# Ten fields by one-hot lookup, gathers field by field over whole blocks, and a last block in halves with plain float32 layers

**Profiler page.** The page is one execution under the profiler, slowest core; times in us unless marked ns, Lnnn a source line. Parts: engine busy times, 40 slices in busy tenths (PEclk is TensorE's granted clock), DMA queues, the critical chain, the costliest instruction groups (busy, mean ns, idle before and its releaser), DMA issues.

```text
span 405.3 us, 14215 instructions
## 1 busy us (share of the span) xinstructions
PE 321.7 (79%) x6049; PEld 297.7 (73%) x6049; DVE 220.4 (54%) x684; ACT 135.6 (33%) x265; POOL 276.2 (68%) x292
## 2 busy tenths in 40 slices
PE   0566669859999799895999599996999699968556
PEld 0456568748988689885988499885988589858456
DVE  1799558914595637734395526835395527702123
ACT  2254323224233524341433324341434324332202
POOL 5777777777777777777777777777777777771000
PEclk9999989998999989996999979996999889996958
DMA  7966824682267115631257115641357115320320
GB/s 206 208 199 171 225 61 115 138 202 59 56 133 200 54 52 115 195 77 52 65 136 188 52 52 113 192 89 52 64 146 177 52 52 117 108 55 21 52 57 1
DMA packets 41518, 44.15 MB, mean 109 GB/s; under 512 B 29268, under 2 KB 34396, under 8 KB 40494
## 3 DMA queue, kind: packets, MB, share of 16 engines
q1 hardware_dynamic: 32278, 24.91, 25.8%
q0 software_dynamic: 9216, 18.89, 17.4%
HBM read 38.12 MB, written 5.65 MB: 108 GB/s over the span
## 4 chain that ended last, share of the span: by engine, by line
POOL 49%; issue 18%; PE 16%; DVE 7%; DMA 5%; SPq 2%; ACT 1%; POOLq 0%; ACTq 0%; DVEq 0%
POOL rows L259 49%; PE ps_o L286 5%; DVE onehot L619 4%; PE ps_g L311 3%; PE ps_m L325 3%; DMA h<-small_tables 3%; DVE tbl_lo L610 2%; DMA rows<-tables,idx 2%; SPq L213 2%; PE ps_t L297 2%; PE ps_o L369 1%; DMA x<-interaction_scratch 1%; PE ps_m L352 1%; PE ps_t L369 1%; PE ps_g L382 1%
## 5 line engine op out<-in xcount | busy, mean ns | idle before, releaser
L259 POOL DMA_INDIRECT rows<-tables,idx x288 | 276.0, 958 | 90.2 <-issue 86.3
L619 DVE TENSOR_SCALAR onehot<-oh_ids,rownum 125x256 fp32r<-125x256 int32 x512 | 159.6, 384 | 103.6 <-PE ps_o L286 66.7
L286 PE MATMUL ps_o<-onehot,tbl_hi 125*128 125x256 f32 x512 | 139.8, 307 | 31.6 <-DMA ident<-identity 14.9
L286 PE MATMUL ps_o<-onehot,tbl_lo 125*128 125x256 f32 x512 | 134.1, 296 | 0.4 <-issue 0.4
L286 PEld LDWEIGHTS ps_o<-onehot,tbl_hi 125*128 125x128 f32 x512 | 104.9, 205 | 39.0 <-DMA ident<-identity 14.9
L286 PEld LDWEIGHTS ps_o<-onehot,tbl_lo 125*128 125x128 f32 x512 | 105.2, 205 | 0.6 <-issue 0.6
L486 ACT ACTIVATE emb<-ps_o 128x256 f32<-128x256 f32 x64 | 38.4, 717 | 84.4 <-PE ps_o L286 84.4
L297 PE MATMUL ps_t<-ident,rows 128*128 128x128 f32 x288 | 46.3, 292 | 23.3 <-DMA rows<-tables,idx 23.2
L311 PE MATMUL ps_g<-emb 128*32 128x27 f32 x4096 | 54.9, 198 | 12.2 <-issue 5.9
L495 ACT ACTIVATE emb<-ps_t 128x512 f32<-128x512 f32 (+1 forms) x80 | 50.9, 664 | 37.2 <-PE ps_t L297 36.7
L311 PEld LDWEIGHTS ps_g<-emb 128*32 128x32 f32 x4096 | 46.3, 112 | 23.1 <-issue 16.0
(11 more groups left out here) (53 smaller groups left out, 211.8 us busy)
## 6 DMA issues: line engine op xcount, KB each, us to landing
oh_ids<-onehot_ids SPq DMA_DIRECT2D x8, 896.0 KB
rows<-tables,idx POOLq DMA_INDIRECT x288
interaction_scratch<-inter SPq DMA_DIRECT2D x32, 91.0 KB
x<-interaction_scratch SPq DMA_DIRECT2D x24, 117.0 KB
interaction_scratch<-inter SPq DMA_DIRECT2D x32, 81.2 KB
x<-small_tables SPq DMA_DIRECT2D x4, 448.0 KB
h<-small_tables SPq DMA_DIRECT2D x4, 448.0 KB
dense<-dense_t SPq DMA_DIRECT2D x8, 128.0 KB
```

Of the source, the lines that this page charges most:

```text
L259: pool.indirect_dma_start(rows[h][:, k, :], None, tables[k], bass.IndirectOffsetOnAxis(ap=idx[:, NG * (2 * i + h) + k:NG * (2 * i + h) + k ...
L286: mm = pe.matmul(o, tbl[p][:, k, c, :], onehot[k % 2][:, c, :], start=(c + p == 0), stop=(c == TCHUNKS - 1 and p == 1))
L619: op = nc.vector.tensor_scalar(onehot[k % 2][:, c, :], oh_ids[:, k, :], rownum[:, c:c + 1], None, ALU.is_equal)
```

**Timings so far.**

| what | before |
|---|---|
| time, median of 3 runs | 406.42 us (405.59 to 407.51) |
| span of the profiled execution | 405.3 us |
| mean granted TensorE clock | 0.929 of full speed |
| PE busy | 321.7 us (79%) |
| POOL busy | 276.2 us (68%), 288 indirect DMAs |
| DVE busy | 220.4 us (54%) |
| ACT busy | 135.6 us (33%) |
| chain that ended last | POOL 49%, issue 18%, PE 16%, DVE 7%, DMA 5% |

**Reference program.**

```python
e = stack([tbl_f[ids[:, f]] for f in range(26)], axis=1)      # (2048, 26, 128) float32
combined = concatenate([dense[:, None, :], e], axis=1)        # (2048, 27, 128)
inter = einsum('bfd,bgd->bfg', combined, combined)
z = concatenate([dense, inter[:, iu, ju]], axis=1)            # 351 pairs above the diagonal
h = concatenate([z, dense], axis=1)                           # (2048, 607)
h = maximum(h @ W_top1 + b_top1, 0)                           # 512 wide
h = maximum(h @ W_top2 + b_top2, 0)                           # 256 wide
y = h @ W_top3                                                # (2048, 1)
```

**Patch.**

- Fields 21 and 22 join the looked-up fields: 10 are looked up and 16 gathered.
- A gather now takes one field for 128 of a block's 256 samples, and a group is 4 gathers, two fields over the whole block. The rows lie in a ring of 7 groups. In the last block a group is 4 fields of one half.
- `emb` is one buffer for the whole block; all four gram banks of a block run one after the other at its end. Loops are written out.
- The one-hot matrices are made and released in half fields (4 parts of 4 chunks), from ids in 16 bits. Tables are staged through 4 buffers in place of 2.
- The last block's grams run half by half, each with a scratch region and loads of its own, and its layers are single float32 products, with float32 weights loaded anew into `emb`.

The core of the diff:

```diff
-ONEHOT = [3, 7, 9, 10, 11, 13, 15, 17]
+ONEHOT = [3, 7, 9, 10, 11, 13, 15, 17, 21, 22]
...
-        oh_ids = sb("oh_ids", [TPART, NO, BLOCK], i32)
-        rows = [sb(f"rows{h}", [128, NG, DIM]) for h in range(2)]
-
-
-        EW = HALF * FEATURES
-        emb = [sb(f"emb{h}", [128, EW + 32 - FEATURES]) for h in range(2)]
+        rownum = sb("rownum", [128, TCHUNKS])
+        idx = sb("idx", [128, BLOCKS * GROUPS * 4], i32)
+        oh_ids = sb("oh_ids", [128, 2, NO // 2, BLOCK], i16)
+        rows = sb("rows", [128, RING, 4, DIM])
+        emb = sb("emb", [128, EW])
         tbl = [sb(f"tbl_{p}", [TPART, NO, TCHUNKS, DIM], f32r) for p in ("hi", "lo")]
-        onehot = [sb(f"onehot{s}", [TPART, TCHUNKS, BLOCK], f32r) for s in range(2)]
+        onehot = sb("onehot", [TPART, PARTS, PCH, BLOCK], f32r)
...
+        inter_flat = inter[:, :, :].rearrange("p g t -> p (g t)")
+        stage = [x[:, :, :].rearrange("p c b -> p (c b)"), h1[:, :, :].rearrange("p c b -> p (c b)"),
+                 inter_flat[:, 0:1024], inter_flat[:, 1024:2048]]
...
+        def store_last(eng, h, b, quads):
+            f0, f1 = BANDS[b]
+            g0, g1 = f0 + 1, f1 + SHIFTS
+            for j in quads:
+                e = HALF * h + QROWS * j
+                eng.dma_start(last_scratch[f0:f1, g0:g1, e:e + QROWS],
+                              inter[QROWS * j + f0:QROWS * j + f1, g0:g1, QROWS * h:QROWS * (h + 1)]
+                              ).then_inc(last_stored[h][b], 16)
+        def load_last_x(eng, h, c):
+            b = (PAIR_F * (c + 1) - 1) // BANDS[0][1]
+            for k in range(b + 1):
+                eng.wait_ge(last_stored[h][k], 16 * QUADS)
+            src = bass.AP(tensor=last_scratch.tensor,
+                          offset=(PAIR_F * c * (WRAP + 1) + 1) * BLOCK + HALF * h,
+                          ap=[[BLOCK, SHIFTS], [(WRAP + 1) * BLOCK, PAIR_F], [1, HALF]])
+            eng.dma_start(x[0:PAIR_ROWS, c, HALF * h:HALF * (h + 1)], src
...
+            load_stage(2)
+            load_stage(3)
             load_dense(0)
+            load_oh_ids(0, 1)
             for dst, src in ((w3s, w3), (b1s, b1), (b2s, b2)):
                 sp.dma_start(dst[:, :], src).then_inc(w3_biases_loaded, 16)
-            for n in range(2, len(items)):
-                if n == NO:
-                    next_dense(0)
-                if n == NO + 1:
-                    next_oh_ids(0)
+            for n in range(NS, 9):
                 load_stage(n)
-            sp.wait_ge(stage_split, len(items))
-            turn_interactions(0)
-            with sp.Fori(1, BLOCKS - 1) as i:
-                next_block_loads(i)
-                turn_interactions(i)
-            turn_interactions(BLOCKS - 1)
+            next_oh_ids(0, 0)
+            next_dense(0)
+            for n in range(9, ITEMS):
+                load_stage(n)
+            next_oh_ids(0, 1)
+            for i in range(1, BLOCKS):
...
+            sp.wait_ge(x_split, XCHUNKS * LAST)
+            sp.dma_start(x[:, PAIR_CHUNKS, :], dense_x[LAST]).then_inc(x_loaded[PAIR_CHUNKS], 16)
+            sp.wait_ge(gram_copied, 2 * (BANKS * LAST + 2))
+            for b in range(2):
+                store_last(sp, 0, b, range(QUADS))
+            sp.wait_ge(transposed, GROUPS * LAST + 2)
+            sp.dma_start(w1_last[0:112, 0:PAIR_CHUNKS, :], w1_pairs[0:112]).then_inc(w_last_loaded, 16)
+            sp.dma_start(w1_last[112:PAIR_ROWS, 0:PAIR_CHUNKS, :], w1_pairs[112:PAIR_ROWS]
+                         ).then_inc(w_last_loaded, 16)
+            sp.dma_start(w1_last[:, PAIR_CHUNKS, :], w1_dense[:, 0, :]).then_inc(w_last_loaded, 16)
+            sp.dma_start(w1_second, w1_dense[:, 1, :]).then_inc(w_last_loaded, 16)
+            sp.dma_start(w2_last, w2).then_inc(w_last_loaded, 16)
+            for c in range(PAIR_CHUNKS):
+                load_last_x(sp, 0, c)
+            sp.wait_ge(gram_copied, 2 * BANKS * BLOCKS)
+            store_last(sp, 1, 0, range(QUADS))
+            for c in range(PAIR_CHUNKS):
+                load_last_x(sp, 1, c)
...
             pool.wait_ge(idx_loaded, 16)
             for i in range(BLOCKS):
...
+                for g in range(GROUPS):
+                    G = GROUPS * i + g
+                    wait(pool, transposed, G - RING + 1)
+                    for k in range(4):
+                        if i < LAST:
+                            field = 2 * g + k // 2
+                        else:
+                            field = 4 * (g % (GROUPS // 2)) + k
+                        pool.indirect_dma_start(
+                            rows[:, G % RING, k, :], None, tables[field],
+                            bass.IndirectOffsetOnAxis(ap=idx[:, 4 * G + k:4 * G + k + 1], axis=0),
+                        ).then_inc(gathered[G % RING], 16)
...
+            def lookup(i, k):
+                u = k // 2
+                if i == 0:
+                    pe.wait_ge(stage_split, k + 1)
+                if k % 2 == 0:
+                    wait(pe, onehot_placed, UNITS * i + u - 1)
+                b = (UNITS * i + u) % 2
+                o = ps_o[b][:, BLOCK * (k % 2):BLOCK * (k % 2 + 1)]
+                for q in range(2):
+                    part = 2 * (NO * i + k) + q
+                    pe.wait_ge(onehot_ready, part + 1)
+                    for c in range(PCH):
                         for p in range(2):
...
+                            mm = pe.matmul(o, tbl[p][:, k, PCH * q + c, :], onehot[:, part % PARTS, c, :],
+                                           start=(q + c + p == 0), stop=(q == 1 and c == PCH - 1 and p == 1))
                     mm.then_inc(onehot_used, 1)
...
+            def transposes(i, g):
+                G = GROUPS * i + g
+                pe.wait_ge(gathered[G % RING], 64 * (G // RING + 1))
+                wait(pe, rows_placed, G - 1)
+                for k in range(4):
+                    mm = pe.transpose(ps_t[G % 2][:, 128 * k:128 * (k + 1)], rows[:, G % RING, k, :],
                                       ident[:, :])
                 mm.then_inc(transposed, 1)
...
+            def grams(i, banks):
+                for q in banks:
+                    if q == 0:
+                        pe.wait_ge(rows_placed, GROUPS * i + (GROUPS if i < LAST else GROUPS // 2))
+                        pe.wait_ge(onehot_placed, UNITS * (i + 1))
+                        pe.wait_ge(dense_placed, i + 1)
+                    if i == LAST and q == 2:
+                        pe.wait_ge(rows_placed, GROUPS * BLOCKS)
+                    wait(pe, gram_copied, 2 * (BANKS * i + q - 1))
+                    for u in range(BANK_ROWS):
+                        for j in range(QUADS):
+                            a = (HALF * (q // 2) + QROWS * j + BANK_ROWS * (q % 2) + u) * FEATURES
+                            mm = pe.matmul(
+                                ps_g[q % 2][QROWS * j:QROWS * j + FEATURES, FEATURES * u:FEATURES * (u + 1)],
+                                emb[:, a:a + FEATURES], emb[:, a:a + FEATURES],
+                                start=True, stop=True, tile_position=(0, QROWS * j))
+                    mm.then_inc(gram_done, 1)
...
+            def last_layer1(h):
+                if h == 0:
+                    pe.wait_ge(onehot_placed, UNITS * BLOCKS)
+                    pe.wait_ge(w_last_ready, 1)
+                    pe.wait_ge(x_loaded[PAIR_CHUNKS], 16 * BLOCKS)
+                    for c in range(PAIR_CHUNKS):
+                        pe.wait_ge(last_x_loaded[0][c], 16)
+                    order = [(c, n) for n in range(K1) for c in XORDER]
+                else:
+                    pe.wait_ge(rows_placed, GROUPS * BLOCKS)
+                    pe.wait_ge(h2_ready, K2 * LAST)
+                    pe.wait_ge(y_copied, LAST)
+                    order = [(c, n) for c in XORDER for n in range(K1)]
+                for c, n in order:
+                    if h == 1 and n == 0 and c < PAIR_CHUNKS:
+                        pe.wait_ge(last_x_loaded[1][c], 16)
                     r = PAIR_ROWS if c < PAIR_CHUNKS else 128
...
+                    mm = pe.matmul(last_l1(h, n), w1_last[0:r, c, 128 * n:128 * (n + 1)],
+                                   x[0:r, c, HALF * h:HALF * (h + 1)],
+                                   start=(c == XORDER[0]), stop=(c == XORDER[-1]))
+                    if c == XORDER[-1]:
+                        mm.then_inc(last_l1_done, 1)
...
+            lookup(0, 9)
+            pe.wait_ge(grams_cleared, 2)
+            grams(0, range(BANKS))
+            pe.wait_ge(w3_biases_loaded, 16 * 3)
+            for i in range(1, LAST):
+                lookup(i, 0)
+                lookup(i, 1)
+                transposes(i, 0)
+                transposes(i, 1)
+                lookup(i, 2)
+                lookup(i, 3)
+                transposes(i, 2)
+                lookup(i, 4)
+                lookup(i, 5)
+                transposes(i, 3)
+                lookup(i, 6)
+                lookup(i, 7)
+                transposes(i, 4)
```

(283 more changed lines are left out.)

434 lines of the change are left out of this document (127 added, 307 removed).

**Predicted.** TensorE was to bound the middle blocks: first block about 59 us, second starting about 2 us late, six blocks of 42 us to 313, last gram at 359, 27 us more to 386, 387 as a time; range 377 to 400 us.

**Outcome.** New time over old: 1.0475, so slower.

| what | before | after |
|---|---|---|
| time, median | 406.34 us | 425.99 us (425.45 to 426.73) |
| ratio, 95% interval | | 1.0475 (1.0446 to 1.0505) |
| span of the profiled execution | 405.3 us | 423.3 us |
| mean granted TensorE clock | 0.929 | 0.891 |
| chain that ended last | POOL 49%, PE 16% | PE 70%, POOL 3% |

The changed kernel is 4.8% slower.

A forecast was written before the change was run, and what follows sets the result against it.

The forecast's parts named there:

- That GpSimd would stop setting the pace: Middle blocks: 32 gathers need 40.3 us of GpSimd, where 36 took 45.3 us, so the bound passes to TensorE.
- A block of 42 us: Middle blocks: TensorE some 43 us at clock 0.92, about 41 at a higher clock, with small VectorE waits; 42 us taken.
- The strongest way to a slower kernel: Late interactions, one-hots behind splits: TensorE and VectorE wait mutually; block 47 us, total about 415; slower by over 0.5%: 0.07.
- The first block: Bound by table splits and one-hots to 49.1 us; last lookup 2.2 us and four gram banks of 1.88 bring about 59.
- The last block: Last gram some 46 us after six middle blocks, at 359 us; then 27 us to the end, against 31 before.

**Why the prediction was wrong.**

It forecast 387 us, and 425.99 us was measured. The main cause is one that its sum left out: TensorE's instructions did not arrive fast enough. The change writes TensorE's block loop out and at the same time puts all four gram banks of a block in one run. In one such run TensorE stopped three times for 4.8 us in all, waiting for no engine, while four packets of instructions came. With TensorE's blocks 2 to 6 put back into a loop, and the run left as it was, the stops and the clock's fall were gone from the loop's later passes: the run took 8.2 us in place of 11.9, a block 42.9 in place of 47.8, and the kernel 403.54 us in place of 428.35 for the same kernel written out (one run; the changed kernel itself took 425.99): 0.992 (0.988 to 0.995) of the kernel before. The first pass of that loop, whose instructions still had to come, stopped for 1.48, 2.23 and 2.02 us in its gram run; the four later passes didn't stop there, and from 165 to 340 us one packet of instructions moved in place of 20. The slowdown of the change is therefore this cost: with the stops out of the middle blocks 3 to 6 alone the kernel is slightly faster than the kernel before, though still 16.5 us above the forecast.

**That GpSimd would stop setting the pace: right.** Gathers made up 49% of the chain before and 3% after, and 6% with TensorE's loop, where the stops no longer lengthen its blocks. 32 gathers in place of 36 took the bound away, and what TensorE does in a block set the time.

**A block of 42 us: wrong, and this is the step that failed.** The forecast took TensorE's busy time before, 39.06 us of 45, and added the lookups. Six blocks ran from 64.4 to 355.3 us, 48.5 each, which is 39 us more than the forecast. One of 47.8 us is made of 4.3 us of stops (1.08, 1.50 and 1.76 in its chain), 1.57 us by which its first two lookups, right behind the run of the block before, were longer, with a granted clock of 0.50 in their first part (5.41 against 3.84 us; clock 0.72 over both, after 0.84 in that run), and 41.9 us of the rest. So the estimate of the work was nearly right (the loop gave 42.9 us). What failed is that the sum took this busy time over and put nothing for TensorE waiting for its own instructions, though the four banks, which had stood apart, now ran one after the other. The kernel before showed the price already: in its last block, which isn't in its loop, two banks stand next to each other, and right behind the 1.88 us of grams from which the forecast took its price of a bank its chain reads

```profile
374.12 2.35 issue
376.47 0.67 PE ps_g L311 x42
```

and one packet of instructions moved from 372 to 377 us.

A bank of grams is 128 matmuls and 128 weight loads, 256 instructions in under 2 us (pieces of 128 matmuls took 1.72 and 1.85), while a lookup has 32 instructions in 1.92 us. The queue that brings TensorE's instructions (its packets rose from 18 to 48 where only TensorE's loop was written out) moved 0.80 MB in 49 packets, some 16 KB each. The stops came 128 matmuls apart and the pieces of the run started 3.7 and 3.5 us apart, and one packet moved in each of the three stretches that end with a stop. From this comes the estimate that a bank's instructions took about 3.6 us to come and 1.8 us to run. That 256 instructions make up one packet is inferred from these counts. In this run the stops were 1.2 to 2.0 us each.

**Neither half of the cause does it alone.** Writing out TensorE's loop in the kernel before raised its instruction packets from 18 to 48 and left its time as it was (ratio 1.0014, 0.9993 to 1.0034). Its gram banks stand apart, and the gram matmuls' issue waits grew by 4.2 us only; besides, GpSimd set the pace there and could hide them, and no run separates the two reasons. The four banks in a row in a loop's later passes took 8.2 us, at a clock of 1.00 and without a stop. So of the runs with the banks in a row that were read, the long ones (11.9 us in the changed kernel, 13.8 in the loop's first pass, 149.51 to 163.32) are those during which packets came (4 and 3); by the estimate above a bank's packet came more slowly than the bank ran. The issue waits cost time where TensorE had most of the chain that ended last (70% in the changed kernel); where it had 8% and GpSimd 57%, in the kernel before written out, the time stayed. That the loop's later passes need no fetch is read from the packets, one in 175 us. With blocks 3 to 6 as later passes the kernel has 24 packets fewer (25 in place of 49), six a pass. A pass has 784 matmuls and 784 weight loads, which at the inferred 256 instructions a packet is about six packets too, an estimate of 100 KB. How large a loop's body may be before its later passes fetch again was not tested. The loop's jump behind the run of block 4 was followed by a wait of 0.33 us, and the loop was the faster form by 22.5 us (24.8 against the one run of its own kernel written out).

**The strongest way to a slower kernel, VectorE and TensorE waiting for each other around the layers: wrong as a cause.** Its time of 415 us was on the right side, but the waits that it names are 1.4 us a block between layers 1 and 2 (6.15 us, of which two lookups and two groups of transposes take 4.72) and 1.0 us before layer 3, and they are still there in the looped kernel, which took 403.54 us.

**Setting the banks apart repairs it only in part.** With a lookup between the banks, still written out, the kernel took 411.51 us and a block 46.25 us: 14.5 us were won, where the loop won 22.5. Gram issue waits fell from 36.6 to 13.2 us, but the grams of a block were spread over 13.4 us in place of 11.9, and their way over the scratch moved onto the chain: two DMAs of 3.8 and 3.6 us came on the chain in front of layer 1.

**The first block: forecast 59 us to its last gram and 61 to the next block's start; it was 64.4.** The grams started at 51.1 us, as forecast, but took 13.3 us in place of 7.5 (TensorE's timeline, with the idle time before in brackets):

```profile
51.09 2.32 PE L368 MATMUL ps_g<-emb 128*27 128x27 f32 x150 [1.09 <-ACT emb L553]
55.38 1.28 PE L368 MATMUL ps_g<-emb 128*27 128x27 f32 x106 [1.97 <-issue]
58.46 0.49 PE L368 MATMUL ps_g<-emb 128*27 128x27 f32 x22 [1.80 <-ACT inter L584]
```

Stops of the same kind took 1.97, 0.43 and 1.39 us. Another 1.80 us TensorE waited for ScalarE to copy the first grams, which the chain traces to the splits of the weights before it. The forecast had put 2 us for the weight splits, but behind the grams; here they held up the grams themselves, and the second block started right behind them. This part was not tested by itself.

**The last block: 73 us forecast, 68.0 measured (355.3 to 423.3), with two errors that offset each other.** From its start to the last gram it took 50.1 us in place of 46, with stops of 2.43 and 2.17 us in its gram pairs. With TensorE's middle blocks looped, the same written-out last block took 63.0 us (337.7 to 400.7): its first two lookups took 4.1 us in place of 7.3, so a part of the cost reaches into it from the gram run before. From the last gram, at 405.4, to the end it took 17.9 us in place of 27. That the sum of the two came within 5 us is in part luck. The 31 us of the kernel before had been counted from 374.1, but that is where its last gram run stopped for 2.35 us; its grams ended at 377.1, so it was 28. The chain after that point shows TensorE at the layers almost without a gap, and no store or load of the interactions:

```profile
405.47 5.45 PE ps_o L428 x32
...
418.70 1.69 PE ps_g L442 x14
```

The first half's layers fill the time in which the second half's interactions go out and come back: their stores were issued from 406.26 us and their loads from 410.55 to 413.16, and the second half's first products (`ps_t L428`, 415.12 us) stand on the chain with no DMA before them. The gain of 10 us in this stretch is real in the trace, but no run put the old last block back, so that its share in the end result is not shown separately.

**What to carry to other kernels.**

Before a loop is written out, or short instructions are put in a row, count instructions per microsecond: a stretch of written-out code that starts 256 instructions in under 2 us outran the supply here, and 4.8 us of one block went to waits marked "issue", which the busy times don't show. A rate read from a stretch that stands alone may not hold for a run of such stretches: at 1.88 us a bank four banks were to take 7.5 us, and they took 11.9. Look in the trace before for a place where two of them already stand together; here it had a stop of 2.35 us. And when the bound moves to another engine, look again at the small stops that were hidden until then: gram issue waits of 10.1 us went with an unchanged time where GpSimd's gathers were 57% of the chain, while the loop, which took them from 36.6 to 19.5 us with TensorE at 70% of the chain, won 22.5 us.

**What the runs showed of the hardware.**

- The instruction queue moved packets of about 16 KB (0.80 MB in 49), and in a written-out run of small matmuls the stops ended about 3.6 us apart, one packet each. In a loop of some 1,570 instructions (784 matmuls and as many weight loads) the first pass had the packets and the stops; from 165 to 340 us one packet moved, against 20 in the written-out code, and the gram runs of blocks 3 to 6 had no stops.
- In the changed kernel the granted clock fell to 0.50 late in a run with stops of 1.2 to 2.0 us (256 to 262 us) and came back to 1.00 in the lookups behind it (0.79 from 262 to 264, 1.00 from 264 us; means of 0.84 over the run and 0.72 over the first two lookups); in the looped kernel it stayed at 1.00 through the same 512 matmuls without stops.
- The comparison that makes one-hots took 384 ns from 32-bit ids and 379 ns from 16-bit ids, with the same output type.
